# Nine early attention rows fetched from DRAM to all partitions, in place of selecting matrix products, in an attention GRU

**Profiler page.** One profiled execution on the slowest core, in us unless ns is written; L12 is line 12 of the kernel. 1 busy time (PEld: TensorE's weight loads), 2 busy tenths in 40 slices (PEclk: granted clock), 3 DMA queues, 4 the chain that ended last, 5 costly groups with the idle time before them and its releaser, 6 DMA issues.

```text
span 2159.5 us, 37742 instructions
## 1 busy us (share of the span) xinstructions
PE 2092.6 (97%) x10632; PEld 1734.2 (80%) x10632; DVE 1775.7 (82%) x5264; ACT 1260.3 (58%) x2135; POOL 1072.5 (50%) x866
## 2 busy tenths in 40 slices
PE   7888899999999999999999999999999999999999
PEld 7777799997777777777777777777777777777778
DVE  7999899997777777877777877777787777777787
ACT  1000121115777777777777777777777777777776
POOL 0000033324666666666666666666666666666664
PEclk9999999999999999999999999999999999999999
DMA  9999999997342343234234323423432342333320
GB/s 408 430 430 430 426 429 429 428 429 273 130 162 97 121 142 125 97 130 161 97 121 139 128 97 128 163 97 121 141 126 97 127 164 97 121 136 131 113 82 11
DMA packets 76704, 416.67 MB, mean 193 GB/s; under 512 B 4088, under 2 KB 4216, under 8 KB 55304
## 3 DMA queue, kind: packets, MB, share of 16 engines
q1 hardware_dynamic: 76680, 416.40, 49.8%
HBM read 415.04 MB, written 1.34 MB: 193 GB/s over the span
## 4 chain that ended last, share of the span: by engine, by line
PE 83%; DMA 9%; DVE 5%; issue 2%; ACT 1%; POOL 0%; SPq 0%; DVEq 0%; POOLq 0%; ACTq 0%
DMA pair_buf<-in_pair 9%; PE xg_ps L459 4%; PE xg_ps L461 4%; PE r_ps L469 4%; PE xg_ps L460 4%; PE hg_ps L465 4%; PE u_ps L469 4%; PE r_ps L460 4%; PE u_ps L461 4%; PE r_ps L459 4%; PE r_ps L461 4%; PE u_ps L460 4%; PE u_ps L466 4%; PE r_ps L466 4%; PE hg_ps L469 4%; PE r_ps L465 4%
## 5 line engine op out<-in xcount | busy, mean ns | idle before, releaser
L321 POOL TENSOR_TENSOR x_lo<-pair_buf,x_hi 128x512 fp32r<-128x512 f32 (+1 forms) x394 | 500.0, 1269 | 627.0 <-ACT x_hi L681 627.0
L348 POOL TENSOR_TENSOR ua<-u,att_bc 128x512 f32<-128x512 f32 (+1 forms) x399 | 505.1, 1266 | 33.3 <-ACT u L672 31.6
L663 ACT ACTIVATE xg_ps<-xg_ps,w_nat 128x512 f32<-128x512 f32 (+1 forms) x399 | 259.9, 651 | 363.8 <-PE xg_ps L461 363.7
L859 DVE SCALAR_TENSOR_TENSOR keep<-ua,h_ps 128x512 f32<-128x512 f32 (+1 forms) x398 | 268.6, 675 | 233.1 <-POOL ua L348 231.2
L880 DVE TENSOR_TENSOR h_lo<-h_ps,h_hi 128x512 fp32r<-128x512 f32 (+1 forms) x397 | 269.8, 680 | 83.5 <-ACT h_hi L677 81.6
L672 ACT ACTIVATE u<-u_ps,gate_bias 128x512 f32<-128x512 f32 (+1 forms) x410 | 278.9, 680 | 89.7 <-PE u_ps L469 89.7
L667 ACT ACTIVATE r<-r_ps,gate_bias 128x512 f32<-128x512 f32 (+1 forms) x410 | 278.6, 679 | 73.1 <-PE r_ps L469 58.4
L875 DVE SCALAR_TENSOR_TENSOR xg_ps<-hg_ps,w_nat,r 128x512 f32<-128x512 f32 (+1 forms) x399 | 293.6, 736 | 1.4 <-PE xg_ps L487 0.8
L869 DVE TENSOR_TENSOR h_ps<-xg_ps,keep 128x512 f32<-128x512 f32 (+1 forms) x396 | 272.1, 687 | 13.9 <-DVE xg_ps L864 0.4
L864 DVE TENSOR_TENSOR xg_ps<-ua,xg_ps 128x512 f32<-128x512 f32 (+1 forms) x399 | 269.8, 676 | 4.7 <-ACT xg_ps L663 3.4
L424 PE MATMUL h_ps<-w_att,pair_buf 128*128 128x129 f32 x1600 | 226.1, 285 | 38.3 <-DMA pair_buf<-in_pair 34.4
(11 more groups left out here) (112 smaller groups left out, 4342.8 us busy)
## 6 DMA issues: line engine op xcount, KB each, us to landing
pair_buf<-in_pair SPq DMA_DIRECT2D x70, 2560.0 KB, 17.6
pair_buf<-in_pair SPq DMA_DIRECT2D x78, 1280.0 KB, 8.8
att_bc<-att_dram SPq DMA_DIRECT2D x77, 1280.0 KB, 7.1
pair_buf<-in_pair SPq DMA_DIRECT2D x10, 1536.0 KB, 14.6
pair_buf<-in_pair SPq DMA_DIRECT2D x10, 1024.0 KB, 16.6
att_bc<-att_dram SPq DMA_DIRECT2D x1, 768.0 KB, 5.3
w_nat<-in_w_all SPq DMA_DIRECT2D x1, 515.5 KB, 26.7
att_dram<-attT_lo SPq DMA_DIRECT2D x2, 256.0 KB
```

The costliest lines, as they stand in the source:

```text
L321: nc.gpsimd.tensor_tensor(x_lo[s][:, cols], x[:, cols], x_hi[s][:, cols].bitcast(F32), ALU.subtract)\
L348: nc.gpsimd.tensor_tensor(ua_sb[q][:, cols], u_sb[q][:, cols], att_bc[g][:, c, t % TC, cols], ALU.mult)\
```

**Old kernel.**

| | before |
|---|---|
| median of 3 runs | 2160.55 us (2160.19 to 2160.97) |
| the profiled execution | 2161.34 us, span 2159.5 us |
| busy: TensorE, weight load, VectorE | 2092.6 (97%), 1734.2 (80%), 1775.7 (82%) us |
| busy: ScalarE, GpSimd | 1260.3 (58%), 1072.5 (50%) us |
| main queue | 416.40 MB, 49.8% of 16 engines' span |
| chain that ended last | PE 83%, DMA 9%, DVE 5% |

**Reference program.**

```python
B, T, IN, H = (1024, 200, 128, 128)
aw = jnp.einsum('bti,hi->bth', targets, W_w) + W_b
att = jax.nn.softmax(jnp.sum(aw * history_states, -1, keepdims=True), axis=1)
xu = jnp.einsum('bth,oh->bto', history_states, xu_w) + xu_b      # xr, xg likewise

def step(h, xs):
    xu_t, xr_t, xg_t, a_t = xs
    u = jax.nn.sigmoid(xu_t + h @ hu_w.T + hu_b) * a_t
    r = jax.nn.sigmoid(xr_t + h @ hr_w.T + hr_b)
    g = jnp.tanh(xg_t + r * (h @ hg_w.T + hg_b))
    return ((1.0 - u) * h + u * g, None)

h, _ = jax.lax.scan(step, h0, xs)
out = jnp.concatenate([h, targets[:, 0]], axis=-1) @ ln2_w.T + ln2_b
```

**Patch.** Nine attention rows of the group loaded first (steps 1 to 9) no longer come through TensorE. The store of the first 128 weights of that group, which used to follow all loads, is issued in the second group's second round of loads; SyncE waits for it, and then sends rows 1 to 4 (1024 KB over 128 partitions) ahead of that round's last load and rows 5 to 9 (1280 KB) behind it. They go into `att_bc[0]`, which is free until the main loop. GpSimd multiplies with these rows where it used the evicted one; the products, the selecting matrix and the eviction stay for row 0 alone.

```diff
--- before.py
+++ after.py
@@ -106,6 +106,7 @@
         out_sb = [att_bc[0][:, 0, g, :] for g in range(G)]
         x_kept = att_bc[1][:, :, :, :].rearrange("p c t n -> p (c t) n")
         x_pre = XB
+        rows = att_bc[0][:, :, :, :].rearrange("p c t n -> p (c t) n")
         row_sb = keep_sb[0]
         g_pre = keep_sb[1]
         h_pre = h_fin[0]
@@ -154,6 +155,7 @@
         sel_ready = sem("sel_ready")
         row_mm = sem("row_mm")
         row_out = sem("row_out")
+        rows_in = [sem(f"rows_in{c}") for c in range(2)]
         keep_x = sem("keep_x")
         early_hi = sem("early_hi")
         early_lo = sem("early_lo")
@@ -255,16 +257,29 @@
                 load_pair(b, 1, b)
             free(A_ITERS, BUFS - 1, 0)
             load_parts_at(BUFS - 1, 1, BUFS - 1)
-            with nc.Fori(1, A_ITERS, engines=(ENGINE.SP,), hint_back_edge=True) as i:
+            def load_rows(c, first, end):
+                sp.dma_start(rows[:, first:end, :], att_dram[0, first:end, :].partition_broadcast(P)).then_inc(rows_in[c], DMA)
+
+            for b in range(BUFS - 1):
+                free(1, b, 1)
+                load_pair(b, 1, BUFS + b)
+                if b == 1:
+                    store_att_lo(0)
+            sp.wait_ge(att_out, DMA)
+            load_rows(0, 1, TC)
+            free(1, BUFS - 1, 1)
+            load_parts_at(BUFS - 1, 1, 2 * BUFS - 1)
+            load_rows(1, TC, LEAD)
+            with nc.Fori(2, A_ITERS, engines=(ENGINE.SP,), hint_back_edge=True) as i:
                 for b in range(BUFS - 1):
                     free(i, b, 1)
                     load_pair_at(b, 1, i * BUFS + b)
                 free(i, BUFS - 1, 1)
                 load_parts_at(BUFS - 1, 1, i * BUFS + BUFS - 1)
 
-            store_att_lo(0)
             store_att_hi(0)
             sp.wait_ge(att_out, 2 * DMA)
+            sp.wait_ge(ua_done, TC)
             load_att(0, 0, LEAD)
             for g in range(G):
                 sp.wait_ge(a_v, 2 * (UNITS - BODY + (2 * g + 1) * TC))
@@ -278,6 +293,7 @@
             for g in range(G):
                 sp.wait_ge(a_v, 2 * (UNITS - BODY + (2 * g + 2) * TC))
                 load_x(g, 1, 3 if g == 0 else 1)
+            sp.wait_ge(ua_done, LEAD)
             load_att(0, 1, LEAD + TC)
             load_att(1, 1, TC)
             store_att_hi(1)
@@ -321,10 +337,9 @@
                 nc.gpsimd.tensor_tensor(x_lo[s][:, cols], x[:, cols], x_hi[s][:, cols].bitcast(F32), ALU.subtract)\
                     .then_inc(xl_done, 1)
 
-            def pre_weigh(t, n):
+            def pre_weigh(n, row):
                 pool.wait_ge(u_done, n + 1)
-                pool.wait_ge(row_out, t + 1)
-                nc.gpsimd.tensor_tensor(ua_sb[0][:, :], u_sb[0][:, :], row_sb[:, :], ALU.mult).then_inc(ua_done, 1)
+                nc.gpsimd.tensor_tensor(ua_sb[0][:, :], u_sb[0][:, :], row, ALU.mult).then_inc(ua_done, 1)
 
             def pre_state(t):
                 nc.gpsimd.tensor_tensor(g_pre[:, :], g_pre[:, :], h_pre[:, :], ALU.subtract).then_inc(pre_step, 1)
@@ -370,18 +385,22 @@
             nc.gpsimd.tensor_tensor(row_lo[:, :], attT_lo[:, 0, :], row_hi[:, :].bitcast(F32), ALU.subtract)\
                 .then_inc(row_lo_ready, 1)
             split_low(2, x_pre, x_kept[:, 1, :])
-            pre_weigh(0, 0)
+            pool.wait_ge(row_out, 1)
+            pre_weigh(0, row_sb[:, :])
             pool.wait_ge(pre_zero, 1)
             pool.wait_ge(g_done, 1)
             pre_state(0)
             pre_low(0)
-            pre_weigh(1, 2)
-            with nc.Fori(2, A_ITERS, engines=(ENGINE.Pool,), hint_back_edge=True) as i:
-                pool.wait_ge(g_done, i + 1)
-                pre_state(i - 1)
-                split_low(i + 1, x_pre, x_kept[:, bass.ds(i, 1), :].rearrange("p a n -> p (a n)"))
-                pre_low(i - 1)
-                pre_weigh(i, i + 1)
+            pool.wait_ge(rows_in[0], DMA)
+            pre_weigh(2, rows[:, 1, :])
+            for c, first, end in ((0, 2, TC), (1, TC, A_ITERS)):
+                pool.wait_ge(rows_in[c], DMA)
+                with nc.Fori(first, end, engines=(ENGINE.Pool,), hint_back_edge=True) as i:
+                    pool.wait_ge(g_done, i + 1)
+                    pre_state(i - 1)
+                    split_low(i + 1, x_pre, x_kept[:, bass.ds(i, 1), :].rearrange("p a n -> p (a n)"))
+                    pre_low(i - 1)
+                    pre_weigh(i + 1, rows[:, bass.ds(i, 1), :].rearrange("p a n -> p (a n)"))
             pool.wait_ge(g_done, LEAD + 1)
             pre_state(LEAD - 1)
             pre_low(LEAD - 1)
@@ -546,15 +565,13 @@
                     if j == 2:
                         update_of_history(i + 2, 0, x_pre, FULL, i + 1)
                     if j == 5:
-                        pe.wait_ge(row_out, i)
+                        pe.wait_ge(row_out, 1)
                         reset_of_history(i + 1, x_pre, FULL)
                     if j == 6:
                         reset_of_state(0, FULL, i)
                     if j == 8:
                         state_hi(u_ps[0], HU, 0, FULL, False)
                         state_lo(u_ps[0], HU, 0, FULL).then_inc(u_mm, 1)
-                    if j == 10:
-                        att_row(i, i + 1)
                     if j == 11:
                         pe.wait_ge(rg_done, i + 1)
                         state_hi(hg_ps, HG, 0, FULL, True)
@@ -563,7 +580,6 @@
                         candidate_of_history(i + 1, 0, x_pre, FULL)
                     unit_a(T, i, j)
             update_of_history(MAIN + 1, 0, MAIN % XB, FULL, LEAD)
-            pe.wait_ge(row_out, LEAD)
             reset_of_history(MAIN, MAIN % XB, FULL)
             pe.wait_ge(a_dots, 2 * UNITS + V_BANKS)
             gates_of_state(MAIN, 0, 0, FULL, LEAD)
@@ -743,22 +759,19 @@
             act.wait_ge(rg_done, 2)
             candidate(1, 0, g_open, FULL)
 
-            def pre_gates(i, t):
+            def pre_gates(i):
                 pre_round(i - 1)
-                act.wait_ge(row_mm, i)
-                select(t)
                 keep_dots(i, T - HALF, 1)
                 reset_gate(i + 1, 0, FULL)
                 update_gate(i + 1, 0, 0, FULL)
                 keep_dots(i, T, 0)
-                evict_row(i)
                 candidate(i + 1, 0, g_pre, FULL)
 
-            pre_gates(1, slice(1, 2))
+            pre_gates(1)
             with nc.Fori(2, A_ITERS, engines=(ENGINE.Activation,), hint_back_edge=True) as i:
                 act.wait_ge(xg_mm, i + 1)
                 split_pre(i, x_kept[:, bass.ds(i, 1), :].rearrange("p a n -> p (a n)"))
-                pre_gates(i, bass.ds(i, 1))
+                pre_gates(i)
             nc.scalar.preload_act_table(ACT.Exp)
             pre_round(LEAD - 1)
             keep_dots(0, UNITS - HALF, 1)
```

**Effect.** New time over old: 1.0028, so close to no change.

| | before | after |
|---|---|---|
| median | 2160.76 us (8 runs, 2160.19 to 2161.16) | 2166.53 us (8 runs, 2166.15 to 2167.02) |
| ratio | | 1.0028, 95% interval 1.0018 to 1.0037 |
| the profiled execution, and its span | 2161.34 us, 2159.5 us | 2166.15 us, 2164.3 us |
| main queue | 416.40 MB | 418.76 MB |

A forecast was written before the change was run, and what follows sets the result against it. The prediction took the full queue at about 429 GB/s as the limit of the second group's loads: 7.4 us of transfers less 2.5 us, a little less for a faster queue, made 4.5 us later, 2165.0 us (2159.0 to 2169.0).

The forecast's parts named there:

- a shortened round: Second group's loads: a round shortened without the selecting products covers 0.5 us of TensorE's wait for the later loads.
- a slightly faster queue: Second group's loads: takes a little off the sum of 7.4 - 2.5 us, leaving 4.5 us; no separate size given.
- The price of the transfers: Queue in the second group's loads: 2304 KB of rows and a 256 KB store land every later load 7.4 us later.
- The slack of 2 us: Second group's loads: rounds have some 1.4 us of slack, perhaps 2 or 3 in places; 2 taken off the delay.
- The products were read as part of the pace: Second group's rounds: two selecting products, 0.23 us each, stand on the 24.46 us chain; without them about 24.0 us.
- the products' gain can't be used: Second group's loads: with the queue as the limit, the other rounds' gain from dropped products can't be used.
- The other side: Second group's loads: more slack or rows slipping in cheaply saves 4.2 us of products, giving 2156.3 us; faster had 0.12.
- SyncE's wait: Experiments' rival, second group's loads: the wait for the store, not the bytes, delays later loads; no chance given.

**Why the prediction came out right, and which of its steps did not hold.**

The main cause is the load on the queue. During the second group's loads the transfers stand behind each other in one full queue that moves 428 to 429 GB/s in the kernel before; 2560 KB more in it (2304 KB of rows and a store of 256 KB) make every later load land about 6 us later, and the kernel took 2166.5 us instead of 2160.8. With the transfers put in and all selecting products kept it took 2167.0 us; with the products dropped and no transfer added it took 2160.9 us, as the kernel before. The change paid in the queue for what it saved on an engine that was waiting for that queue. The prediction, 2165.0 us with a range of 2159 to 2169, had this mechanism and nearly its size: it added 7.4 us of transfers, took off 2 us of slack in the queue 0.5 us for a shortened round and a little for a slightly faster queue, and came to 4.5 us later; measured are 5.8. Two of these terms were off in opposite directions, and that they nearly cancelled is luck.

- **The price of the transfers** was put at 7.4 us, between 6.1 (2304 KB of rows and the store of 256 KB at the full rate) and 8.7 (a slope taken from two sends of different size in other stages). The low bound was nearly right. The first load behind the rows landed 6.1 us later than before (314.63 against 308.51); the round that waits for it starts 6.0 us late, the last round 6.1. With the transfers put in and the products kept the last round starts 6.5 us late. The slope came from two landings, 7.1 us for 1280 KB and 5.3 for 768 KB, in stages where the queue moved about a third of the full rate (97 to 164 GB/s in most slices); in the full queue the rows of 1024 and 1280 KB landed 2.5 and 3.1 us behind the transfer ahead of them, as their size asks.
- **The slack of 2 us** wasn't there. It was worked out as a round of 24.46 us less 17.0 us of landing less a quarter of a round, 6.1 us, for the reading of a buffer. Both shares were too small for the buffer that a round starts with: in the kernel before it was loaded anew 6.8 us after the round's start (462.31 against 455.49), and the load took 17.5 us, together 24.3 of the 24.46 us. With no transfers and the products gone the last round started 0.15 us earlier and the kernel gained nothing. Even one row and the store, 512 KB, cost 1.6 us.
- **The products were read as part of the pace:** "Without them a round could take about 24.0 us". That step failed: 24.0 us is a round with them. With the transfers put in and the products kept, the kernel had rounds of 24.0 us as long as it was behind and its data already lay there, while the loads still landed 24.5 us apart; without the products such a round took 23.6 us in the kernel after (340.40 to 363.98). The 24.46 us were the queue's: four loads of 10.49 MB in 24.46 us are 429 GB/s, and in the kernel before the rounds of the first group, which have no early GRU steps in them, took 24.4 us as well (208.02 to 232.41). The chain hid this, because TensorE's first product of a round waits both for a buffer's load and for VectorE to empty a bank, and the profile names what came last by its records. It named VectorE, with 0.47 us idle; without the selecting products this idle time became 0.68 us and bore the name of the load. In the kernel before the two came within 0.1 us of each other, but the product started 0.13 us behind the load's landing in each of the last seven rounds (479.82 and 479.95 us in the last), as in the kernels where the load is named. The trace of the kernel before alone could have shown it.
- **That the products' gain can't be used** held. The prediction gave 0.5 us for it, a single shortened round. Measured are 0.5 us between the kernels with and without the products when the transfers are in (2167.0 and 2166.5, whose runs overlap), and none when they aren't.
- **The other side**, that the rows slip in cheaply and the 4.2 us of products are saved (2156.3 us), needed slack in the queue. With the products dropped and nothing sent the kernel took 2160.9 us, so not even a free row would have brought it.
- **SyncE's wait** for the landed store, 9.5 us in the changed kernel, looks bad in the chain (15.7 us of DMA, store to landing) and costs next to nothing: the same sends without store and wait took 2167.0 us. While SyncE waits, the queue has work: the load issued just ahead of the wait lands at 296.8 us, 7 us after its end at 289.7, and the DMA engines' share stays at 0.97 to 1.03 from 280 to 292 us.
- **The lost clock** isn't the cause either. TensorE stood idle for 6.3 us ahead of the round that waits for the load behind the rows. In the two stretches of 4 us in which this wait ends and the products start again (312 to 320 us) its granted clock was 0.58 and 0.56 of full, and eight records took 2.09 us instead of 1.12. The Trainium skill's page "TensorE: Matmul & The Clock Gate" (Part 1) describes a gate that passes half the pulses after idleness, and the trace agrees: full speed is the level of 2.4 GHz, and these stretches lie near the one of 1.2 GHz. The next round started 7.3 us late (340.40 against 333.12), but the rounds behind it were shorter than the queue's, and at 388.18 us the lag was 6.1 us again. The loss of clock was repaid before the loads ended.

The Trainium skill's page "DMA: Bandwidth & Descriptors" (Where 436 GB/s comes from) puts the ceiling of the ports between the DMA engines and SBUF at 435 GB/s. The rate of 426 to 430 GB/s in eight slices of the page before, the second to the ninth, agrees with a queue close to that ceiling, to which nothing can be added for nothing. The same section holds that between HBM and SBUF a lower limit of about 358 GB/s binds; these loads of a single core moved more, and the measurement decides.

**What to carry to other kernels.**

Before work is moved from an engine to a queue, divide the bytes of a loop round by its time: if that is the rate that the queue shows where it is surely the limit (here 429 GB/s in both groups' loads), the round belongs to the queue, even when the engines read 97% busy and the chain names no DMA. Bytes added there cost about size over rate or more (here 6.0 to 6.5 us for 2560 KB, where 6.1 are asked, and 1.6 to 2.3 us for 512 KB, where 1.2 are), and engine time saved there was worth nothing. An idle bit that returns at each round's first use of a loaded buffer is the place to look: add the time to landing to the load's issue, and see whether the product starts right behind it, whatever the chain names.

**What the runs showed of the hardware.**

A single row of 2 KB sent to all 128 partitions moved slowly for its share: 313 GB/s over 4 us at a share of 0.98, where the stretch behind it moved 430. It landed 1.22 us behind the load ahead of it, where four rows sent together (four times the bytes) took 2.47 us. Its 128 packets of 2 KB took 206 ns each on average; the 1152 packets of 2 KB in which four and five rows of the input were sent took 88 ns. With the row and a store of 256 KB the last round started 2.3 us later than without (482.07 against 479.80 us), not 1.2; the row's 0.6 us above its size are a part of that. Why it is slow, and whether reading one row 128 times is the reason, wasn't tried.
